# An attention and sign-matmul layer on eight cores: normed tiles transposed by DMA in two pairs of buffers, and weight steps, projections and small sums placed anew

### What does this kernel compute?

```python
xn = _layernorm(x)
def lora_linear(x, W, b, Bm, Am):                  # rank 16, SCALING 0.5
    out = einsum('bld,od->blo', x, W) + b
    return out + 0.5 * einsum('blr,or->blo', einsum('bld,rd->blr', x, Bm), Am)
q, k, v = (split16heads(lora_linear(xn, W, b, B, A)) for each of q, k, v)
attn = lora_linear(merge(softmax(q @ k.T * 128 ** -0.5) @ v), Wo, bo, Bo, Ao)
a = sign(_layernorm(xn) * gamma + beta)
signed_w = sign(weight - mean(weight, axis=1))
ffn = (einsum('bsi,oi->bso', a, signed_w) + bias) * alpha
out = x + attn + ffn
```

### What was edited?

The normed tile is no longer transposed on TensorE and copied out by VectorE: the SyncE queue transposes it by DMA from one of two buffers to one of two others, and stores it from there; the second of either pair lies in memory that only the attention stage used. The 24 weight steps of the ffn stage go from two in each of tiles 1 to 12 to two in each of two tiles out of three (tiles 1 to 17), with the weight's transpose and the next load in the third. AT keeps the order of the transposes, and GpSimd picks the columns of a block with a stride. In the last query chunk of a head the projections are four to a step for 8 steps and then two, with their evictions, the norm and the spread some steps earlier. The last sum of the softmax weights stands behind the first half tile of the output stage. Waits on the store of the normed tile and on its transposes are renamed throughout.

```diff
-    xnbf = place("xnbf", D, BF16, 2)
+    xnbf = [place("xnbf0", D, BF16, 2), place("xnbf1", D, BF16, 2, at=k0_at + 16384)]
     abf = place("abf", D, BF16, 2)
     aT = [place(f"aT{i}", D, FP8, 1) for i in range(2)]
-    xnT = place("xnT", D, BF16, 2)
+    xnT = [place("xnT0", D, BF16, 2), place("xnT1", D, BF16, 2, at=k0_at + 16384 + 4096)]
...
+    def w_steps(t):
+
+        j, r = divmod(t - 1, 3)
+        return [4 * j + 2 * r, 4 * j + 2 * r + 1] if 0 <= j < 6 and r < 2 else []
+
+    def share(qc, g):
+
+        if qc == NQC - 1:
+            return (4 * g, 4 * g + 4) if g < 8 else (16 + 2 * g, 18 + 2 * g)
+        return 3 * g, 3 * g + 3
...
+            def turn_x(t):
+
+                sp.wait_ge(S("xnb"), t + 1)
+                if t >= 2:
+                    sp.wait_ge(S(f"st_xn{t % 2}"), 16 * (t // 2))
+                sp.dma_start_transpose(xnT[t % 2].ap().rearrange("p (c n) -> p c n", n=128),
+                                       xnbf[t % 2].ap()).then_inc(S(f"ld_xt{t % 2}"), 16)
+
+            def stored_xn(n):
+                for i in range(2):
+                    sp.wait_ge(S(f"st_xn{i}"), 8 * n)
+
+            turn_x(0)
             for t in range(NT):
                 if t >= 1:
                     sp.wait_ge(S("ffe"), 2 * t)
@@ -293,30 +317,28 @@
                         sp.wait_ge(S(f"st_r{(t - 1) % 4}"), 16 * ((t - 1) // 4 + 1))
                     sp.dma_start(xr[(t + 3) % 4].ap(), x_d.ap()[(t + 3) * 128:(t + 4) * 128, :]).then_inc(
                         S(f"ldx{(t + 3) % 4}"), 16)
-                if t == 0:
-                    sp.wait_ge(S("tevX"), 2)
-                    sp.dma_start(s_xn.ap()[0], xnT.ap()).then_inc(S("st_xn"), 16)
+                sp.wait_ge(S(f"ld_xt{t % 2}"), 16 * (t // 2 + 1))
+                sp.dma_start(s_xn.ap()[t], xnT[t % 2].ap()).then_inc(S(f"st_xn{t % 2}"), 16)
                 if t + 1 < NT:
-                    sp.wait_ge(S("tevX"), 2 * (t + 2))
-                    sp.dma_start(s_xn.ap()[t + 1], xnT.ap()).then_inc(S("st_xn"), 16)
-
-                if t in (3, 5, 7, 9, 11, 13):
-                    turn_w((t - 3) // 2)
-                    load_w((t - 1) // 2)
+                    turn_x(t + 1)
+
+                if t in (3, 6, 9, 12, 15, 18):
+                    turn_w(t // 3 - 1)
+                    load_w(t // 3)
...
-                pool.tensor_copy(AP[m][32 * m:32 * m + R, :], AT[32 * m:32 * m + R, row * 128:(row + 1) * 128]).then_inc(
-                    S("ap"), 1)
+
+                pool.tensor_copy(AP[m][32 * m:32 * m + R, :].rearrange("r (i c) -> r c i", c=16),
+                                 AT[32 * m:32 * m + R, :].rearrange("r (c p) -> r c p", p=128)[
+                                     :, :, 8 * row:8 * row + 8]).then_inc(S("ap"), 1)
 
                 pool.wait_ge(S("ap"), j + 1)
 
@@ -463,9 +487,9 @@
                 factor(j)
             pool.wait_ge(S("ld_gb"), 32)
             for t in range(NT):
-                if t in (4, 6, 8, 10):
+                if t in (4, 7, 10, 13):
                     pool.wait_ge(S("ub"), t)
-                    factor(t // 2 + 1)
+                    factor((t - 1) // 3 + 2)
...
-            def transposes_x(t):
-                pe.wait_ge(S("xnb"), t + 1)
+            def transposes_a(t):
+                pe.wait_ge(S("sgn"), t + 1)
                 if t == 0:
                     pe.wait_ge(S("fw_evA"), NCH)
                     pe.wait_ge(S("fw_evB"), NCH)
                 else:
                     pe.wait_ge(S("tevA"), 2 * t)
                 for j in range(8):
-                    ins = pe.transpose(trA[:, j * 128:(j + 1) * 128], xnbf[:, j * 128:(j + 1) * 128], ident.ap())
-                ins.then_inc(S("trX"), 1)
-                for j in range(8, 16):
-                    ins = pe.transpose(trB[:, (j - 8) * 128:(j - 7) * 128], xnbf[:, j * 128:(j + 1) * 128], ident.ap())
-                ins.then_inc(S("trX"), 1)
-
-            def transposes_a(t):
-                pe.wait_ge(S("sgn"), t + 1)
-                pe.wait_ge(S("tevX"), 2 * t + 1)
-                for j in range(8):
                     ins = pe.transpose(trA[:, j * 128:(j + 1) * 128], abf[:, j * 128:(j + 1) * 128], ident.ap())
                 ins.then_inc(S("trA"), 1)
-                pe.wait_ge(S("tevX"), 2 * t + 2)
                 for j in range(8, 16):
                     ins = pe.transpose(trB[:, (j - 8) * 128:(j - 7) * 128], abf[:, j * 128:(j + 1) * 128], ident.ap())
                 ins.then_inc(S("trA"), 1)
@@ -599,22 +613,18 @@
                 if og == 1:
                     ins.then_inc(S("ffm"), 1)
 
-            transposes_x(0)
             transposes_a(0)
             for t in range(NT):
                 ffn(t, 0, 0)
                 ffn(t, 0, 1)
-                if t + 1 < NT:
-                    transposes_x(t + 1)
-                if 1 <= t <= 12:
-                    e = 2 * (t - 1)
-                    w_step(e, pj[0], mcn["w", e] - 1)
+                ws = w_steps(t)
+                if ws:
+                    w_step(ws[0], pj[0], mcn["w", ws[0]] - 1)
                 ffn(t, 1, 0)
                 if t + 1 < NT:
                     transposes_a(t + 1)
-                if 1 <= t <= 12:
-                    e = 2 * (t - 1) + 1
-                    w_step(e, pj[1], mcn["w", e] - 1)
+                if ws:
+                    w_step(ws[1], pj[1], mcn["w", ws[1]] - 1)
                 ffn(t, 1, 1)
...
-                            project(C, 3 * g, 3 * g + 3)
+                            project(C, *share(qc, g))
                         if g >= 1:
                             values(U - 1)
                         if g == 15:
@@ -724,12 +734,10 @@
                             weight_sum(QC - 1)
                         if g == 11 and ws:
                             w_step(ws[1], mc, mcn["w", ws[1]])
-                        if g == 13 and C < H * NQC and C % 2:
+                        if g == (12 if qc == 7 else 13) and C < H * NQC and C % 2:
                             norm(C // 2)
-                        if g == 15 and qc == 7 and h + 1 < H:
+                        if g == 14 and qc == 7 and h + 1 < H:
                             spread(h + 1)
-            weight_sum(LAST)
-
 
             pe.wait_ge(S("ld_wo"), 16)
             pe.wait_ge(S("exd"), 128 * H)
@@ -749,6 +757,8 @@
                                             woT[:, ic * D + col:ic * D + col + 512],
                                             start=(ic == 0), stop=(ic == NCH - 1), skip_group_check=True)
                     ins.then_inc(S("om"), 1)
+                    if F == 0:
+                        weight_sum(LAST)
...
-                dve.tensor_scalar(AT[32 * m:32 * m + R, :].rearrange("r (p c) -> r c p", c=16),
-                                  psA[m % 2].ap().bitcast(BF16)[0:R, :].rearrange("r (c p) -> r c p", p=128),
+                dve.tensor_scalar(AT[32 * m:32 * m + R, :], psA[m % 2].ap().bitcast(BF16)[0:R, :],
                                   LORA_SCALING, None, ALU.mult).then_inc(S("at_ev"), 1)
...
-            def evict_x(t):
-                if t >= 1:
-                    dve.wait_ge(S("st_xn"), 16 * t)
-                dve.wait_ge(S("trX"), 2 * t + 1)
-                dve.tensor_copy(xnT[:, 0:1024], avb.ap().bitcast(BF16)).then_inc(S("tevX"), 1)
-                dve.wait_ge(S("trX"), 2 * t + 2)
-                dve.tensor_copy(xnT[:, 1024:2048], mc.ap().bitcast(BF16)).then_inc(S("tevX"), 1)
...
-                if t + 1 < NT:
-                    evict_x(t + 1)
-                if 1 <= t <= 12:
-                    w_evict(2 * (t - 1), pj[0])
+                ws = w_steps(t)
+                if ws:
+                    w_evict(ws[0], pj[0])
                 ffn_out(t, 0)
-                if 1 <= t <= 12:
-                    w_evict(2 * (t - 1) + 1, pj[1])
+                if ws:
+                    w_evict(ws[1], pj[1])
...
-                if t >= 1:
-                    act.wait_ge(S("trX"), 2 * t)
-                act.activation(xnbf.ap(), xr[t % 4].ap(), AF.Identity, bias=s[:, 28:29], scale=s[:, 27:28]).then_inc(
+                if t >= 2:
+                    act.wait_ge(S(f"ld_xt{t % 2}"), 16 * (t // 2))
+                act.activation(xnbf[t % 2].ap(), xr[t % 4].ap(), AF.Identity, bias=s[:, 28:29], scale=s[:, 27:28]).then_inc(
...
-                        if g == 6 and C < H * NQC:
+                        if g == (4 if qc == 7 else 6) and C < H * NQC:
                             evict_p(3 * C)
-                        if g == 11 and C < H * NQC:
+                        if g == (8 if qc == 7 else 11) and C < H * NQC:
                             evict_p(3 * C + 1)
```

More of the change, by code:

```diff
@@ L295, in _ @@
                         S(f"ldx{(t + 3) % 4}"), 16)
-                if t == 0:
-                    sp.wait_ge(S("tevX"), 2)
-                    sp.dma_start(s_xn.ap()[0], xnT.ap()).then_inc(S("st_xn"), 16)
+                sp.wait_ge(S(f"ld_xt{t % 2}"), 16 * (t // 2 + 1))
```

(26 more changed lines are left out.)

### What does the profiler show before the change?

The page is one execution under the profiler, slowest core; times in us unless marked ns, Lnnn a source line. Parts: engine busy times, 40 slices in busy tenths (PEclk is TensorE's granted clock), DMA queues, the critical chain, the costliest instruction groups (busy, mean ns, idle before and its releaser), DMA issues.

```text
span 4430.6 us, 61370 instructions; the slowest of 8 cores (4425.2 to 4430.6 us)
## 1 busy us (share of the span) xinstructions
PE 4227.3 (95%) x20448; PEld 1927.8 (44%) x20448; DVE 2440.3 (55%) x2326; ACT 2838.7 (64%) x2930; POOL 902.7 (20%) x441
## 2 busy tenths in 40 slices
PE   2788999899999999999999999999999999999999
PEld 1444554344444444444444444444444444324444
DVE  7555651365565665655655656656556656671111
ACT  3544552677777777777777777777777777880000
POOL 0444552121111111111111111111111111004331
PEclk7799999999999999999999999999999999999999
DMA  5455454444444444444344344444434434316552
GB/s 171 162 164 179 167 204 158 143 127 139 127 121 135 120 125 143 121 128 126 118 140 126 120 135 120 125 143 120 134 120 124 145 115 124 116 50 224 190 190 114
DMA packets 382072, 615.36 MB, mean 139 GB/s; under 512 B 250512, under 2 KB 283792, under 8 KB 354448
## 3 DMA queue, kind: packets, MB, share of 16 engines
q1 hardware_dynamic: 370976, 577.86, 41.4%
q10 hardware_dynamic: 10800, 33.58, 2.0%
HBM read 451.99 MB, written 109.05 MB: 127 GB/s over the span
## 4 chain that ended last, share of the span: by engine, by line
PE 91%; ACT 3%; DVE 2%; issue 2%; DMA 1%; SPq 1%; ACTq 1%; POOL 0%; DVEq 0%; POOLq 0%
PE pj L634 30%; PE psA L675 19%; PE avb L693 19%; PE psA L747 10%; PE psA L596 9%; ACT pT L1124 2%; PE mc L584 1%; DVE fws L797 1%; PE mc L703 1%; SPq L278 1%; ACTq L981 0%; PE mc L645 0%; PE avb L557 0%; PE mc L560 0%; PE avb L567 0%
## 5 line engine op out<-in xcount | busy, mean ns | idle before, releaser
L1124 ACT ACTIVATE pT<-psA,negc 128x1024 bf16<-128x1024 f32 x2048 | 2256.5, 1116 | 607.7 <-PE psA L675 602.6
L634 PE MATMUL pj<-xc,WT 128*128 128x512 bf16 x6144 | 1643.1, 380 | 0.4 <-DMA WT<-wbf 0.4
L675 PE MATMUL psA<-qT,kT 128*128 128x512 bf16 x4096 | 1220.9, 380 | 42.8 <-ACT pT L1124 42.6
L693 PE MATMUL avb<-pT,vh 128*128 128x512 bf16 x4096 | 1200.7, 380 | 0.4 <-ACT pT L1124 0.4
L634 PEld LDWEIGHTS pj<-xc,WT 128*128 128x128 bf16 x6144 | 601.3, 98 | 727.7 <-issue 5.3
L931 DVE RECIPROCAL rec<-mc 128x512 f32<-128x512 f32 x128 | 429.8, 3358 | 486.7 <-PE mc L703 486.7
L912 DVE TENSOR_TENSOR tre<-pT 128x4096 bf16<-128x4096 bf16 x256 | 585.7, 2288 | 148.6 <-ACT pT L1124 148.6
L675 PEld LDWEIGHTS psA<-qT,kT 128*128 128x128 bf16 x4096 | 387.3, 98 | 550.5 <-issue 120.0
L693 PEld LDWEIGHTS avb<-pT,vh 128*128 128x128 bf16 x4096 | 399.8, 98 | 489.0 <-issue 11.2
L482 POOL TENSOR_TENSOR sq<-qT 128x512 bf16<-128x512 bf16 x128 | 132.9, 1039 | 1855.2 <-ACT qT L1087 1855.2
L596 PE MATMUL psA<-swT,aT 128*128 128x512 fp8e4 x2048 | 464.6, 385 | 42.5 <-DVE xr L849 39.3
(11 more groups left out here) (92 smaller groups left out, 2070.5 us busy)
## 6 DMA issues: line engine op xcount, KB each, us to landing
xc<-s_xn SPq DMA_DIRECT2D x128, 2048.0 KB, 9.3
xr<-x SPq DMA_DIRECT2D x32, 1024.0 KB, 5.8
s_r<-xr SPq DMA_DIRECT2D x32, 1024.0 KB, 4.3
rr<-s_r SPq DMA_DIRECT2D x32, 1024.0 KB, 4.9
out<-rr ACTq DMA_DIRECT2D x32, 1024.0 KB, 3.9
wst<-wq SPq DMA_DIRECT2D x16, 1024.0 KB, 7.6
s_xn<-xnT SPq DMA_DIRECT2D x32, 512.0 KB, 5.1
wst<-wk SPq DMA_DIRECT2D x16, 1024.0 KB, 7.1
```

What stands on the lines that cost most here:

```text
L634: ins = pe.matmul(pj[G % 2].ap(), WT[p][h % 2][:, ic * 128:(ic + 1) * 128], xv[:, :, ic, :], start=(ic == 0), stop=(ic == NCH - 1), skip_g ...
L675: ins = pe.matmul(psA[U % 2][:, j * 512:(j + 1) * 512], kT[h % 2][:, kt * 128:(kt + 1) * 128], qT[h % 2][:, qc * 512:(qc + 1) * 512], star ...
L693: ins = pe.matmul(avb.ap(), vh[h % 2][:, kt * 128:(kt + 1) * 128], pT[HF % 3][:, (kt % 16) * 512:(kt % 16 + 1) * 512], start=(kt == 0), st ...
L1124: act.activation(pT[HF % 3][:, (U % 8) * 1024:(U % 8 + 1) * 1024], psA[U % 2].ap(), AF.Exp, bias=negc[h % 2][:, 2:3]).then_inc(S("exd"), 1)
```

### What were the times without the change?

| what | before |
|---|---|
| time, median of 3 | 4462.35 us |
| time of the profiled execution | 4432.12 us |
| its span, slowest core | 4430.6 us |
| TensorE busy | 4227.3 us (95%) |
| VectorE, ScalarE, GpSimd busy | 55%, 64%, 20% |
| mean granted TensorE clock, first 120 us; 120 to 640 us; 960 to 3950 us | 0.75; 0.93; 1.00 |
| VectorE busy in the first 120 us | 91.76 us |
| from the first to the last ffn matmul of the chain | 145.35 to 700.71 us |
| 16 ffn matmuls, one after another | 3.45 us |
| first 32 ffn matmuls after a wait of some 8 us (from 219.09 us) | 9.07 us |
| VectorE copy of 128x1024 bf16 from PSUM (xnT), mean | 0.68 us |
| DMA transpose of wbf at 203.95 us, on SyncE's queue | 5.42 us |
| load of wst behind it (from 209.43 us) | 6.08 us |
| store to s_r, load of x, median to landing | 4.3 us, 5.8 us |
| DMA traffic | 615.36 MB, 139 GB/s |

### What was expected?

TensorE was taken to set the end nearly everywhere, so its waits were added up: 20 + 50 + 18 + 16 + 6 = 110 us, all on the path, giving 4352 us, range 4318 to 4395.

### Did it help?

Change in run time: -3.2%.

The changed kernel takes 4318.03 us (median of 5 runs) against 4462.77 us for the kernel before: a ratio of 0.9677, 95% interval 0.9658 to 0.9696.

A forecast was written before the change was run, and what follows sets the result against it.

The forecast's parts named there:

- The staging waits: Ffn stage: five TensorE waits of together 39.3 us for a load behind a weight transpose; 50 us counted with the clock.
- The scattered evictions: Setup stage: four scattered VectorE evictions of 8.73 us, about 1.4 us each written contiguously; 20 of 29 us counted.
- The steady tile: Ffn stage: normed tile's TensorE transposes cost about 0.9 us of 15.6 us; 0.6 us back for 31 tiles, 18 us.
- The head ends: Head ends in attention: 16 us counted of the 32 us that remain of the score waits without their longest.
- The last sum: At the end: the 6.1 us TensorE wait for the last weight sum goes, counted as 6 us.
- setup term: Setup stage: contiguous instead of scattered VectorE evictions, counted as 20 us of the 29 us saved.
- tile term: Ffn stage: transposes taken off TensorE, counted as 0.6 us for 31 tiles, 18 us.
- The way to slower: Ffn stage: transposes stretch tiles to 21 us, 32 tiles lose 173 us, end at 4543 us; chance of slower 0.05.

### Why was the prediction right, and what it mis-sized?

**The main cause.** Two things outside the transposes make most of the gain. With the weight steps spread over two tiles in three, and nothing else changed, the span fell by 51.3 us (4430.6 to 4379.3); with the low-rank factors evicted contiguously alone it fell by 30.1 us (to 4400.5). That is 81 of the 115 us between the two spans. All of the change without the DMA transposes gave 100.9 us (4329.7); the transposes put on top of that gave the last 14.4 us, and put into the kernel before by themselves, nothing (4431.6).

**The staging waits, forecast 50 us: right.** The forecast was that five waits for a weight load to the one staging buffer, queued behind a weight transpose, would go, with what the lower clock costs after each. The spacing alone shortened the ffn stage by 50.6 us: 40.2 us of idle time and 10.4 us of the same matmuls done faster, at a mean granted clock of 1.00 instead of 0.96.

**The scattered evictions, forecast 20 us: too small.** I had 29 us saved on VectorE and counted 20, because I feared that the weight loads would bind next. They did not: four evictions went from 8.73 to 1.22 us, and the first ffn matmul came 30.7 us earlier with this edit alone. In the changed kernel it came 33.9 us earlier, 2.9 us of it from the DMA transposes, while the stage's DMA rate rose from 175 to 220 GB/s. The loads had been waiting for their buffers to be read: with the eviction alone SyncE's waits for ScalarE to finish with a buffer fell from 104.6 to 74.2 us.

**The steady tile, forecast 18 us: the mechanism held, the sum did not.** I forecast that taking 0.9 us of transposes out of a 15.6 us tile would give back 0.6 us in each of 31 tiles, since the chain of VectorE and ScalarE, taken as 15.2 us, would come to limit every other tile. (The times that I named for it, 514.11 and 529.13, are 15.02 us apart.) The quiet tiles, without weight work, measure 15.04 to 15.11 us, about the forecast. But over the stage the transposes gave 8.6 us, not 18. The step that failed is that a DMA transpose, which holds SyncE's queue, fits a tile beside the store's wait of 4.3 us: I took 5.42 us for it, from one weight transpose of the kernel before, and counted no loss. But 32 transposes held the queue for 4.9 to 10.0 us, median 6.6, and where a weight transpose and its load stand on the queue too, the tile comes late.

The tile xnbf in the changed kernel (min/median/max ns; the last line in us):

```profile
L302 SPq DMA_TRANSPOSE xnT<-xnbf x32: 4879/6590/9955, 105.2 to 583.3; - x32
...
DMA to landing us min/median/max: 6.4/8.9/13.4
```

The queue's wait for a finished tile, its slack, in the kernel before and in the changed one (us in total, times, longest):

```profile
SPq L288 <- DVE xr L849: 276.1, 31, 11.9
```

```profile
SPq L312 <- DVE xr L850: 52.9, 20, 8.7
```

Of 276 us of slack 53 are left; without the DMA transposes and with all other edits it was 238. In a tile with a weight transpose the queue is busy past the tile's end, and the store and load of the next tile come late. The SyncE queue of the changed kernel at the first such tile, and behind it VectorE's instruction that makes the tile ready for the store at 181.07:

```profile
162.10 0.33 SPq L313 DMA_DIRECT2D s_r<-xr  x1
166.33 0.34 SPq L318 DMA_DIRECT2D xr<-x  x1
...
167.29 8.08 SPq L302 DMA_TRANSPOSE xnT<-xnbf  x1
175.46 4.90 SPq L289 DMA_TRANSPOSE WT<-wbf  x1
180.42 0.56 SPq L294 DMA_DIRECT2D wst<-wk  x1
181.07 0.38 SPq L313 DMA_DIRECT2D s_r<-xr  x1
189.83 0.33 SPq L318 DMA_DIRECT2D xr<-x  x1
...
175.50 1.23 DVE L850 TENSOR_TENSOR xr<-psA,xr 128x1024 f32<-128x1024 f32 x1
```

The same in the kernel with all of the change but the DMA transposes:

```profile
180.52 0.33 SPq L300 DMA_DIRECT2D s_r<-xr  x1
187.87 0.34 SPq L305 DMA_DIRECT2D xr<-x  x1
...
179.21 1.23 DVE L859 TENSOR_TENSOR xr<-psA,xr 128x1024 f32<-128x1024 f32 x1
```

From one s_r store to the next it takes 18.97 us. The tile was ready at 176.73 us, so its store stood behind the two transposes for 4.3 us, and the next load followed that store by 8.76 us where 4.23 us passed in the tile before. In all, 9 of the 31 such stores in the changed kernel went out 1.5 to 5.4 us after their tile was ready, and in the six tiles with a weight load 8.6 to 9.5 us passed from the store to the next load. Without the DMA transposes every store went out within 0.1 us, and 4.4 to 7.4 us passed in those six tiles. So both the turn on the queue and slower transfers behind it are at work; no run tells what each of them costs. The tiles from the first weight load on take 17.0, 16.9 and 16.0 us, and one takes 19.6 us where the loads of the first projection chunks, 2 MB each, join; without the DMA transposes such tiles took 15.6 to 16.0 and at most 17.1 us. TensorE idles 14.0 us of the stage, against 2.5 us without the DMA transposes.

**The head ends, forecast 16 us: 13.7.** The forecast was half of what the scores waited for the next head's shift. Per head 202.7 became 201.8 us. In the three runs that leave the head ends as they were the 15 heads took 3040.6 to 3041.0 us, and with all of the change but the DMA transposes 3029.6, so 11.2 us are the head ends'. The wait of the scores for the new shift went, but the norm, now a step earlier, waits for a weight eviction that stands behind a 2.37 us sum on VectorE: 11.2 us in 14 head ends. One of them in the changed kernel:

```profile
900.59 2.37 DVE L912 TENSOR_TENSOR tre<-pT 128x4096 bf16<-128x4096 bf16 x1
...
903.81 0.40 PE L655 MATMUL mc<-sq,onesb 128*32 128x512 bf16 x4 [1.27 <-DVE wbf L860]
```

**The last sum, forecast 6 us: 7.3**, from the last shift to the first output matmul, and 1.7 us more behind it: the first 9.3 us of the output stage ran at a granted clock of 0.79 after that wait, and run at 1.00 without it.

**The sum and the time.** The terms gave 110 us and the spans differ by 115 us; a setup term 14 us too small and a tile term 9 us too large nearly cancel, which is luck. The predicted time was 4352 us, 34 us above the measured 4318.03, mainly because the sum was taken from the measured median of 4462.35 us while its rows came from an execution of 4432.12 us. Taken from that one it would have been 4322 us. That the median lies inside the range at all, by 0.03 us, is luck too.

**The way to slower.** It needed transposes that stretch a tile to 21 us for the whole stage. The stretching was real, but it did not reach every tile: with the transposes in the kernel before by themselves the five tiles with a weight load grew from about 24 to about 27 us, while the quiet ones took 14.7 and 15.4 us in turn.

### What carries over to other kernels?

Before work moves from an engine with a full schedule to a queue, add up that queue's turn as for an engine: what holds it per tile, what waits in order behind it, and which tiles already fill it; here the same edit gave 14.4 us in a kernel that leaves the weight load a free tile in three, and nothing in the kernel before. Look at short operations whose write is scattered: four of 8.73 us in a stage that fed everything else were worth twice the headline edit. And take a predicted sum from the execution that its rows come from.

### What was not expected of the hardware?

- A DMA transpose of 128x2048 bf16 holds the issuing queue for a median of 6.59 us, where a plain store of the same tile holds it for 0.38 us. A weight transpose of the ffn stage right behind one was mostly shorter, 1.89 to 4.90 us (median 2.01, six of them) in the changed kernel, than one by itself in the kernel before, 4.69 to 7.65 us (median 4.89).
- The transposed tile landed 8.9 us after its issue (median), the plain store of the same 512 KB after 7.4 us. The Trainium skill, page Advanced Engine Details and Errata, section X-Bar Transpose (TRN2), calls transposing DMAs as fast as regular ones. The landing medians here, 8.9 and 7.4 us, come near that; the times on the issuing queue, 6.59 and 0.38 us, do not.
- GpSimd's small copy of a weight block's factors took 1.48 us instead of 1.04 us (medians) with its strided read, and no wait of TensorE for it stands in the list.
